# Keeping the scan's drive term in SBUF, and giving the B and C spreads two PSUM banks each

## The diff under test

`drive` moves from PSUM to an SBUF tile with two buffers, used in turn by n. The two PSUM banks that this frees become a second bank for the B spread (banks 2 and 3) and for the C spread (4 and 5). The waits that guarded the single buffers now guard the buffer two indices back. The tile that holds the selecting matrix while the stage is set up is drive's instead of state's. Nothing that is computed changes.

```diff
--- before.py
+++ after.py
@@ -978,12 +978,10 @@
         pick = sb("pick", [SPLIT, NS * P], BF16)
         v = sb("dt_in", [P, CH, GN])
         dp = ln.xn[0:RANK].rearrange("p t d -> p (t d)")
-        B_BANK, C_BANK, DRIVE_BANKS, SUM_BANK = 2, 3, slice(4, 6), 6
-        decay, state = (sb(n, [P, 2, CH, GN]) for n in ("decay", "state"))
-        drive = banks[:, DRIVE_BANKS, :]
+        decay, drive, state = (sb(n, [P, 2, CH, GN]) for n in ("decay", "drive", "state"))
         seen = sb("seen", [P, 3, CH, GN])
         c_wide = sb("c_wide", [P, 2, GN])
-        rows = state[0:SPLIT].rearrange("p a c n -> p (a c n)")
+        rows = drive[0:SPLIT].rearrange("p a c n -> p (a c n)")
         prep, pick_loaded = signals(nc, ctx, "prep pick_loaded")
         sems = signals(nc, ctx, "widened xs_ready gate_ready lowered dp_biased whole_ready high_part rest middle_part "
                                 "low_part dt_ready dt_biased mag_ready mag_exp mag_log delta_ready dx_ready b_spread "
@@ -1073,19 +1071,19 @@
                     def gather(n):
                         pe.wait_ge(read_out, n + 1)
                         for c in range(CH):
-                            last = pe.matmul(banks[:, SUM_BANK + c, :], consts["ident"], seen[:, n % 3, c, :],
+                            last = pe.matmul(banks[:, 6 + c, :], consts["ident"], seen[:, n % 3, c, :],
                                              start=(n == 0), stop=(n == NS - 1))
                         last.then_inc(gathered, 1)
 
                     for n in range(NS):
                         if S:
                             row = pick[:, n * P:(n + 1) * P]
-                            if n:
-                                pe.wait_ge(driven, n)
-                            pe.matmul(banks[:, B_BANK, :], row, parts[:, 0, :], start=True, stop=True).then_inc(b_spread, 1)
-                            if n:
-                                pe.wait_ge(c_copied, n)
-                            pe.matmul(banks[:, C_BANK, :], row, parts[:, 1, :], start=True, stop=True).then_inc(c_spread, 1)
+                            if n >= 2:
+                                pe.wait_ge(driven, n - 1)
+                            pe.matmul(banks[:, 2 + n % 2, :], row, parts[:, 0, :], start=True, stop=True).then_inc(b_spread, 1)
+                            if n >= 2:
+                                pe.wait_ge(c_copied, n - 1)
+                            pe.matmul(banks[:, 4 + n % 2, :], row, parts[:, 1, :], start=True, stop=True).then_inc(c_spread, 1)
                             if n >= 2:
                                 gather(n - 2)
                         if A:
@@ -1136,7 +1134,7 @@
                             act.wait_ge(c_spread, n + 1)
                             if n >= 2:
                                 act.wait_ge(read_out, n - 1)
-                            act.copy(c_wide[:, n % 2, :], banks[:, C_BANK, :]).then_inc(c_copied, 1)
+                            act.copy(c_wide[:, n % 2, :], banks[:, 4 + n % 2, :]).then_inc(c_copied, 1)
                         if A:
                             make(n)
 
@@ -1197,10 +1195,11 @@
 
                     for n in range(NS):
                         if S:
-                            if n:
-                                dve.wait_ge(scanned, CH * n)
+                            if n >= 2:
+                                dve.wait_ge(scanned, CH * (n - 1))
                             dve.wait_ge(b_spread, n + 1)
-                            dve.tensor_tensor(drive, dx, banks[:, B_BANK:B_BANK + 1, :].broadcast_to([P, CH, GN]), ALU.mult)\
+                            dve.tensor_tensor(drive[:, n % 2, :, :], dx,
+                                              banks[:, 2 + n % 2:3 + n % 2, :].broadcast_to([P, CH, GN]), ALU.mult)\
                                 .then_inc(driven, 1)
                         if A:
                             make(n)
@@ -1210,12 +1209,12 @@
                                 dve.wait_ge(read_out, n - 1)
                             for c in range(CH):
                                 dve.wait_ge(decayed, CH * n + c + 1)
-                                dve.tensor_tensor_scan(state[:, n % 2, c, :], decay[:, n % 2, c, :], drive[:, c, :],
+                                dve.tensor_tensor_scan(state[:, n % 2, c, :], decay[:, n % 2, c, :], drive[:, n % 2, c, :],
                                                        0.0, ALU.mult, ALU.add).then_inc(scanned, 1)
                     if S:
                         dve.wait_ge(gathered, NS)
                         for c in range(CH):
-                            dve.scalar_tensor_tensor(yT[:, c, :], xs[:, c, :], w["Dp"][:, c:c + 1], banks[:, SUM_BANK + c, :],
+                            dve.scalar_tensor_tensor(yT[:, c, :], xs[:, c, :], w["Dp"][:, c:c + 1], banks[:, 6 + c, :],
                                                      ALU.mult, ALU.add).then_inc(skip_added, 1)
                             dve.wait_ge(skip_added, c + 1)
                             dve.tensor_tensor(yT[:, c, :], yT[:, c, :], gate[:, c, :], ALU.mult).then_inc(gated, 1)
```

## The program it belongs to

```python
def step(h, inp):                       # over the tokens of a sequence
    x_t, d_t, B_t, C_t = inp
    dA = jnp.exp(d_t[:, :, None] * A)
    h = dA * h + (d_t * x_t)[:, :, None] * B_t[:, None, :]
    y = jnp.einsum('bdn,bn->bd', h, C_t)
    return (h, y)
...
xs = silu(xs); delta = softplus(dp @ Wdt + bdt)
y = (hidden + xs * Dp) * silu(z)
out = y @ Wout + bout                   # added to x
```

## The kernel as it stood

| | |
|---|---|
| median of three runs | 6941.46 us (6941.22 to 6945.1) |
| the profiled execution | 6945.1 us, span 6943.3 us |
| busy in the span | TensorE 88%, VectorE 63%, ScalarE 51%, GpSimd 32% |
| the stage's groups, 2020 to 2760 us of the span | 740 us |
| VectorE busy in them | 598.15 us |
| TensorE / ScalarE / GpSimd busy in them | 501.68 / 303.88 / 300.95 us |
| granted TensorE clock in them | 0.82 of full speed |

### One profiled run, no edit

One profiled execution on the slowest core, in us unless ns is written; L12 is line 12 of the kernel. 1 busy time (PEld: TensorE's weight loads), 2 busy tenths in 40 slices (PEclk: granted clock), 3 DMA queues, 4 the chain that ended last, 5 costly groups with the idle time before them and its releaser, 6 DMA issues. The chain is left out here.

```text
span 6943.3 us, 128995 instructions
## 1 busy us (share of the span) xinstructions
PE 6121.0 (88%) x50945; PEld 3485.2 (50%) x50945; DVE 4359.7 (63%) x7548; ACT 3527.2 (51%) x5768; POOL 2189.2 (32%) x1461
## 2 busy tenths in 40 slices
PE   7999987999776666999657999999999999999998
PEld 4666664444432222666433555555555555555554
DVE  3444433444347777332447888888887888888885
ACT  2434333665434333444334665666666666666664
POOL 0000000222113334000004555555555555555553
PEclk9999987999868888999768999999999999999998
DMA  1000000222200000000001111111111111111111
GB/s 52 1 1 1 1 1 19 49 48 48 59 5 0 0 0 0 1 0 0 1 13 35 34 40 42 32 40 42 36 33 43 37 32 48 34 32 47 36 40 25
DMA packets 183550, 174.87 MB, mean 25 GB/s; under 512 B 24021, under 2 KB 174070, under 8 KB 182774
## 3 DMA queue, kind: packets, MB, share of 16 engines
q1 hardware_dynamic: 182998, 167.18, 10.1%
HBM read 30.79 MB, written 2.10 MB: 5 GB/s over the span
## 5 line engine op out<-in xcount | busy, mean ns | idle before, releaser
L2280 POOL TENSOR_TENSOR local_ssum<-local_sq 128x512 f32<-128x512 f32 x384 | 697.7, 1817 | 2298.1 <-ACT local_sq L2068 2297.7
L2288 POOL TENSOR_TENSOR local_rot<-local_rot,local_inv_all 128x512 f32<-128x512 f32 x768 | 957.6, 1279 | 90.3 <-DMA local_inv_all<-local_inv 89.9
L1889 PE MATMUL banks<-local_y,local_Wqkv 128*128 128x512 f32 x1536 | 823.9, 618 | 63.8 <-ACT local_sq L2068 61.0
L861 POOL TENSOR_TENSOR cosine_summed<-cosine_probs 128x512 f32<-128x512 f32 x128 | 174.6, 1364 | 1679.8 <-ACT cosine_probs L750 1679.8
L2090 ACT ACTIVATE local_probs<-local_probs,local_npeak 128x1152 f32<-128x1152 f32 x384 | 482.7, 1257 | 354.0 <-DVE local_probs L2194 354.0
L2194 DVE TENSOR_TENSOR local_probs<-banks,band 128x576 f32<-128x576 f32 x768 | 546.0, 752 | 182.8 <-PE banks L1924 177.4
L2174 DVE TENSOR_TENSOR local_rot<-banks,local_rotary_scaled 128x512 f32<-128x512 f32 x768 | 525.3, 684 | 193.3 <-PE banks L1889 187.6
L2068 ACT ACTIVATE local_sq<-banks 128x512 f32<-128x512 f32 x768 | 459.4, 598 | 247.4 <-DVE local_sin L2175 240.6
L2181 DVE TENSOR_TENSOR local_rot<-local_rot,local_sin 128x1024 f32<-128x1024 f32 x384 | 506.9, 1320 | 41.1 <-DVE local_sin L2175 1.4
L1924 PEld LDWEIGHTS banks<-local_rot 32*128 32x128 f32 x12288 | 415.1, 185 | 224.8 <-issue 200.6
L2084 ACT COPY local_v<-banks 128x512 f32<-128x512 f32 x384 | 224.8, 586 | 595.4 <-PE banks L1902 594.9
(11 more groups left out here) (401 smaller groups left out, 11057.1 us busy)
## 6 DMA issues: line engine op xcount, KB each, us to landing
local_inv_all<-local_inv SPq DMA_DIRECT2D x768, 128.0 KB, 2.7
cosine_inv_all<-cosine_inv SPq DMA_DIRECT2D x256, 128.0 KB, 2.7
local_Wqkv<-in_L_ffn_Wqkv_quads SPq DMA_DIRECT2D x36, 256.0 KB, 2.9
local_Wo<-in_L_ffn_Wo_quads SPq DMA_DIRECT2D x6, 512.0 KB, 4.1
experts_w_W<-in_L_ffn_W SPq DMA_DIRECT2D x1, 2048.0 KB
out<-x SPq DMA_DIRECT2D x8, 256.0 KB, 2.3
local_W<-in_L_ffn_W SPq DMA_DIRECT2D x12, 170.5 KB, 2.3
cosine_w_Wqkv<-in_L_attn_w_kv SPq DMA_DIRECT2D x1, 1024.0 KB
```

The costliest lines, as they stand in the source:

```text
L1889: pe.matmul(seqs(banks[:, QK_BANK, :]), Wqkv[:, at:at + P], y_group(g), start=True, stop=True).then_inc(qk_projected, 1)
L2280: pool.tensor_tensor(ssum[:, n % 2, m, :], sq[:, 0, :], sq[:, 1, :], ALU.add).then_inc(square_summed, 1)
L2288: pool.tensor_tensor(a, a, twice(inv_all[:, n % 2, m, of_seq(s)]), ALU.mult).then_inc(united, 1)
```

## On the chip

Slower: a run takes 0.93% more time than it did.

The changed kernel takes 7008.11 us (median of 4 runs, 7004.67 to 7013.96) against 6943.28 us of the kernel before in the same comparison (4 runs, 6941.22 to 6950.06): a ratio of 1.0093, 95% interval 1.0081 to 1.0106. It is slower, by 65 us. The profiled span grew from 6943.3 to 7007.9 us.

A forecast was written before the change was run, and what follows sets the result against it. VectorE was taken to set the pace where the change acts. Scans waiting for GpSimd cost 60 in seven groups plus 16 in the last, 76, less 12 of gains: plus 64, or 7006 us, range 6968 to 7032.

The forecast's parts named there:

- The main cause: First scan of a pair, now with two SBUF operands, stands still until GpSimd's product ends: 1.1 us more an index.
- How many indices pay: Eight of 16 in seven groups, about 8.5 us net each group, 60; last group 15 x 1.1 = 16; together 76 us.
- bare indices: Indices where VectorE has no other work between drive and scan and does not already wait; eight a group pay.
- the gains: 12 us off the loss: 8 from shorter waits for B spreads, 4 from drive not waiting for the scan ahead.
- The cost of an index: VectorE's steady index, 3.63 us before, costs about 4.75 us when the scan waits for GpSimd, 1.1 more.
- The second banks: Two banks each for B and C let spreads go out earlier: 8 us back of drive's 36.3 us B wait.
- The other side: Scan does not wait for GpSimd; only gains remain, 18 us, 6923 us; faster by over 0.2% was given 0.13.

## Looking back

### Why the prediction was right

The prediction was 7006 us, range 6968 to 7032; measured were 7008.

- **The main cause.** The change gives the scan a second operand in SBUF, and such a scan stands still while GpSimd's product runs: a pair of scans went from 2.33 to 3.49 us wherever it follows the drive product directly and has its decay, and the 256 scans from 298.0 to 389.4 us. With one operand of the scan taken from PSUM again, and all else of the change kept but a later release of B's banks, the scans were back at 298.1 us and the kernel took 6920.2 us, 88 less than the changed one; with GpSimd's product cut from 2.35 to 1.28 us and both operands in SBUF, the longest scan fell from 2384 to 1299 ns. This was the step on which the prediction rested, read off another instruction with two SBUF operands, which took 1.23 us alone and 2.34 when issued during GpSimd's product, and it held for the scan. The Trainium skill states the rule (SBUF — State Buffer, "Who interferes with whom"): a VectorE instruction with two SBUF inputs contends with a GpSimd instruction that reads SBUF, and the one that comes second is blocked until the first is through. The trace agrees: the scan, always second, grew by 1.16 us, and GpSimd's product stayed at 2.35 (2.37 at most).
- **How many indices pay.** The prediction counted eight bare indices of 16 in seven groups and 15 in the last. The timeline shows nine extended pairs in each of the seven. With 15 in the last that is 78 at 1.16 us each, and two more pairs, behind a shorter wait for decay, grew by 0.6: together 91.4 us. Three other instructions of VectorE that already met GpSimd's product grew by 3.0 more. So the cost was 94 us and not 76; the gains below made up for it.
- **The cost of an index** was put at about 4.75 us (3.63 and 1.1 make 4.73) and is 4.62. The gains at a steady index were larger than assumed: without the conflict it takes 3.47 us, 0.16 less than before, where 0.1 had been taken. The drive product is 0.04 us shorter, and starts about 0.09 us ahead of the end of the scans instead of 0.03 after it.
- **The second banks** of B and C were credited with 8 us, and this step was wrong. With the move to SBUF alone and one bank each for B and C, the kernel took 7014.3 us, its stage 806.4 us against 804.7 with the banks, and VectorE's wait for B was 23.8 us against 24.3. Under the conflict the scans are so much longer that TensorE is in time with one bank too; the 12 us by which that wait fell, from 36.3 to 24.3, belong to the slower scans. The 8 us fit a kernel without the conflict: with GpSimd's product halved that wait was 30.5 us in the kernel before and 21.6 in the changed one.
- **The other side.** If the scan had not waited, 18 us were expected to be won, for 6923 us. The run with the scan's operand in PSUM took 6920.2, and with GpSimd's product halved the changed kernel was 19.1 us ahead of the kernel before. The gain is real and is hidden under a cost of 88 us, the difference between the changed kernel and the one whose scan reads PSUM.

In sum: by the start of the last group's output projection the stage had grown by 65.2 us. The scans make up 91.4, the three other instructions 3.0 and the waits for the sums over n 0.6; against them stand 12.0 of waits for B, 4.4 of shorter drive products, 1.4 of the wait for decay, and 12 that are left, which fit the overlap of drive with the scans, 0.12 us at each steady index. So the mechanism was right, but the closeness of 7006 to 7008 is in part luck: the cost was put at 76 us and was about 95, the gains at 12 and were about 30, and the two misses nearly cancel.

### What to carry to other kernels

Before moving an operand from PSUM to SBUF to free banks or to gain a buffer, count the SBUF inputs of every VectorE instruction that reads it, and look at what GpSimd runs at that moment. An operand in PSUM can be what keeps the two engines apart, and a single buffer that costs 0.16 us an index can be cheaper than a double one that costs 1.16. In this trace, the sign is an instruction whose longest time is about twice its median (2384 against 1201 ns for the scan), and that ends a fixed time after an instruction of GpSimd: its wait is counted as busy time and stands in no list of waits.

### What was not expected of the hardware

- The scan behaves as the instruction that makes delta does (two SBUF operands, 1.23 us for 1024 elements alone and 2.34 beside GpSimd's product), though it works at half its rate (about 1.2 us for 512 elements): what it loses is the rest of GpSimd's instruction, less 0.13 us with the whole product and 0.15 with the half one.
- VectorE's normalization (L111, one SBUF tensor and two scalars a partition, 0.33 us) took up to 2434 ns beside GpSimd's product of 2.35 us, and up to 1289 when that product was 1.28 us; that was in the first group, and in the other six its longest piece took about 1340 ns with the whole product and at most 343 with the half one. The Trainium skill names this case (SBUF — State Buffer, "Who interferes with whom"): `tensor_scalar` can enter a 2-port mode, and then contends; the two maxima agree, and no run here shows which mode it was in.
- A cast with one SBUF input (L1180, 96x1024) took 1145 ns beside the whole product and 680 beside the half one.
- The kernel before already lost about 2.7 us a group in this way, over its first seven groups, in three instructions: 1.1 in the instruction that makes delta, 1.2 in the normalization and 0.5 in the cast. Halving GpSimd's product brought it to light.
